# Negated maxima placed on chip instead of by DMA, and linear denominators in one pass, in a four-block transformer kernel

### What does this kernel compute?

```python
# block 1 (LA), 16 heads of 64
Q = sigmoid(x @ W_Q); K = sigmoid(x @ W_K); V = x @ W_V
num = einsum(Q, einsum(K, V)); den = einsum(Q, K.sum(axis=1)) + 1e-08
out = (num / den) @ W_fc                      # then + inputs, layer norm, gamma, beta
# block 3 (WA), 16 heads of 8, offsets 0..64, 96, 128, 192
scores = einsum('bhnd,bhnod->bhno', q, K_all) * scale + pos_bias
alpha = softmax(where(valid, scores, -inf))
out = (einsum(alpha, V_all) * sigmoid(x @ Wgate.T + bgate)) @ Wout.T + bout
# blocks 2 and 4 (FF0, FF1)
h = silu(w1 x) * (w2 x); h = gelu(h1 h); h = gelu(h2 h); w3 h
# each: x = x + layernorm(block(layernorm(x)))
```

### What does the change do?

SP issues the query copies and the key copies of a turn as two separate steps of the list. The placing of the maxima by DMA goes; in its place POOL multiplies the pair of parts with a constant mask into `spread` (128 x 2 x 512), TensorE multiplies that with two constant selectors into a PSUM bank, and VectorE adds the bank to qcat. In the linear part the denominators are computed twice, in rows 0 to 15 and 16 to 31 of each group; VectorE subtracts from the second copy its own rounded value, so that one product spreads both parts, and the denominators of two blocks are computed back to back.

```diff
-                if n >= LAG:
-                    order.append(("denominator", n - LAG))
+                if n > LAG and n % 2:
+                    order += [("denominator", n - LAG - 1), ("denominator", n - LAG)]
...
-                    pe.matmul(ps[:, slot, :], headsel[:, f, :], rden_hi[:, c, :, :].rearrange("p a n -> p (a n)"),
-                              start=True, stop=False)
-                    pe.matmul(ps[:, slot, :], headsel[:, f, :], rden_lo[:, c, :, :].rearrange("p a n -> p (a n)"),
-                              start=False, stop=True).then_inc(spread_mm, 1)
+                    pe.matmul(ps[:, slot, :], headsel[:, f, :], rden_parts[:, c, :, :].rearrange("p a n -> p (a n)"),
+                              start=True, stop=True).then_inc(spread_mm, 1)
...
+                nc.vector.tensor_scalar(rden_top[c], rden[c], low_half[:, 0:1], None, ALU.mult).then_inc(dve_own.sem, dve_own.up())
...
                 for g in range(4):
-                    nc.vector.tensor_copy(rden_hi[32 * g:32 * g + 32, c, g, :],
-                                          rden[c][32 * g:32 * g + 32, :]).then_inc(dve_own.sem, dve_own.up())
-                dve.wait_ge(dve_own.sem, dve_own.count)
-                for g in range(4):
-                    nc.vector.tensor_tensor(rden_lo[32 * g:32 * g + 32, c, g, :], rden[c][32 * g:32 * g + 32, :],
-                                            f32(rden_hi[32 * g:32 * g + 32, c, g, :]), ALU.subtract).then_inc(rden_ready, 1)
+                    own = slice(32 * g, 32 * g + 32)
+                    nc.vector.tensor_tensor(rden_parts[own, c, g, :], rden[c][own, :], f32(rden_top[c][own, :]),
+                                            ALU.subtract).then_inc(rden_ready, 1)
...
-                at(max(begin - 0.3, -1.1 + 0.01 * n), "part", n)
+                at(max(begin - 0.3, -1.1 + 0.01 * n), "part", QUERY, n)
+                at(max(r - 0.96, -0.9) + 0.01 * n, "part", KEY, n)
...
-                at(begin + 0.49, "place", n)
+                at(begin + 0.52 if n else -0.31, "place", n)
+                at(begin + 0.6 if n else -0.22, "settle", n)
...
-            elif what == "place":
-
-                n = step[1]
-                c, g = TURNS[n]
-                sp.wait_ge(negrow_ready, n + 1)
-                for i in range(GH):
-                    for k in range(2):
-                        to = ROWS * i + PARTS * HD + k
-                        sp.dma_start(f32(qcat[to:to + 1, g, span(c)]).rearrange("p (m r) -> p m r", r=QB),
-                                     negrow[k * CH // QB:(k + 1) * CH // QB, n % 2, QB * i:QB * (i + 1)]
-                                     ).then_inc(top_in[n % 2], 16)
...
+            elif step[0] == "place":
+
+                n = step[1]
+                pool.wait_ge(negtop_ready, n + 1)
...
+                nc.gpsimd.tensor_tensor(spread, negpair[:, n % 2, :, :, None].broadcast_to([P, 2, CH // QB, QB]),
+                                        own_query[:, None, None, :].broadcast_to([P, 2, CH // QB, QB]),
+                                        ALU.mult).then_inc(negtop_spread, 1)
...
-                pe.wait_ge(negtop_ready, n + 1)
+                pe.wait_ge(negtop_spread, n + 1)
                 bank_free(pe, step)
-                pe.transpose(ps[0:2 * CH // QB, TR, 0:P], negpair[:, n % 2, :, :].rearrange("p k m -> p (k m)"),
-                             ident[:, :]).then_inc(negtop_mm, 1)
+                for k in range(2):
+                    mm = pe.matmul(ps[:, TR, :], row_of[:, k, :], spread[:, k, :, :].rearrange("p m r -> p (m r)"),
+                                   start=(k == 0), stop=(k == 1))
+                mm.then_inc(negtop_mm, 1)
...
-                nc.scalar.copy(negrow[:, n % 2, :], ps[0:2 * CH // QB, TR, 0:P]).then_inc(negrow_ready, 1)
...
+            elif what == "settle":
+
+                n = step[1]
+                c, g = TURNS[n]
+                dve.wait_ge(negtop_mm, n + 1)
+                nc.vector.tensor_tensor(qcat[:, g, span(c)], f32(qcat[:, g, span(c)]), ps[:, TR, :],
+                                        ALU.add).then_inc(negtop_placed, 1)
```

More of the change, by code:

```diff
@@ L173, in build @@
         headsel = place("headsel", 17 * K, NF, P, dt=F32R)
-        rden_hi, rden_lo = place("rden_hi", 18 * K, NC, 4, P, dt=F32R), place("rden_lo", 19 * K, NC, 4, P, dt=F32R)
+        rden_parts = place("rden_parts", 18 * K, NC, 4, P, dt=F32R)
+        rden_top = [place(f"rden_top{c}", 19 * K + c * P, P, dt=F32R) for c in range(NC)]
+        low_half = place("low_half", 19 * K + NC * P, 1)
         headcol = place("headcol", 20 * K, NF, 32)
@@ L194, in build @@
         negpair = sb("negpair", [P, 2, 2, CH // QB])
-        negrow = place("negrow", 19 * K + 256, 2, P, parts=2 * CH // QB)
+        spread = place("spread", 14 * K, 2, CH // QB, QB, dt=F32R)
+        row_of = place("row_of", 19 * K + 512, 2, P, dt=F32R)
+        own_query = place("own_query", 19 * K + 768, QB)
         rden1 = sb("rden1", [P, TC * 4, 2, 1])
@@ L240, in build @@
         k_apart_in = [sem(f"k_apart_in{k}") for k in range(4)]
-        top_in = [sem(f"top_in{k}") for k in range(2)]
-        tops_mm, top_taken, negtop_ready, negtop_mm, negrow_ready = (sem(s) for s in (
-            "tops_mm", "top_taken", "negtop_ready", "negtop_mm", "negrow_ready"))
+        tops_mm, top_taken, negtop_ready, negtop_spread, negtop_mm, negtop_placed, place_in = (sem(s) for s in (
+            "tops_mm", "top_taken", "negtop_ready", "negtop_spread", "negtop_mm", "negtop_placed", "place_in"))
         probs_mm, prob_ready, pv_mm, ot_copied, back_mm, flat_ready = (sem(s) for s in (
@@ L405, in q_order @@
                 order.append(("project", n))
-                if n >= LAG:
-                    order.append(("denominator", n - LAG))
+                if n > LAG and n % 2:
+                    order += [("denominator", n - LAG - 1), ("denominator", n - LAG)]
                 order += extra.get(n, [])
-            order += [("spread", 0), ("project", N_Q - 2), ("denominator", N_Q - 4), ("spread", 1), ("project", N_Q - 1),
-                      ("denominator", N_Q - 3), ("spread", 2), ("spread", 3), ("denominator", N_Q - 2), ("spread", 4),
-                      ("spread", 5), ("denominator", N_Q - 1), ("spread", 6), ("spread", 7)]
+            order += [("spread", 0), ("project", N_Q - 2), ("spread", 1), ("project", N_Q - 1), ("denominator", N_Q - 4),
+                      ("denominator", N_Q - 3), ("spread", 2), ("spread", 3), ("spread", 4), ("denominator", N_Q - 2),
+                      ("denominator", N_Q - 1), ("spread", 5), ("spread", 6), ("spread", 7)]
             outs = [("out", n) for n in range(N_Q)]
@@ L604, in la_dve @@
             dve.wait_ge(kx_copied, NF // 2)
-            dve.wait_ge(la_const_in, 3 * 16)
+            dve.wait_ge(la_const_in, 4 * 16)
             nc.vector.tensor_tensor(ksum_col, headcol, kx[:, :, D:D + 1].broadcast_to([P, NF, 32]),
@@ L615, in invert @@
                 dve.wait_ge(dve_own.sem, dve_own.count)
-                dve.wait_ge(pool_set, 3)
+                nc.vector.tensor_scalar(rden_top[c], rden[c], low_half[:, 0:1], None, ALU.mult).then_inc(dve_own.sem, dve_own.up())
+                dve.wait_ge(dve_own.sem, dve_own.count)
+                dve.wait_ge(pool_set, 2)
                 for g in range(4):
-                    nc.vector.tensor_copy(rden_hi[32 * g:32 * g + 32, c, g, :],
-                                          rden[c][32 * g:32 * g + 32, :]).then_inc(dve_own.sem, dve_own.up())
-                dve.wait_ge(dve_own.sem, dve_own.count)
-                for g in range(4):
-                    nc.vector.tensor_tensor(rden_lo[32 * g:32 * g + 32, c, g, :], rden[c][32 * g:32 * g + 32, :],
-                                            f32(rden_hi[32 * g:32 * g + 32, c, g, :]), ALU.subtract).then_inc(rden_ready, 1)
+                    own = slice(32 * g, 32 * g + 32)
+                    nc.vector.tensor_tensor(rden_parts[own, c, g, :], rden[c][own, :], f32(rden_top[c][own, :]),
+                                            ALU.subtract).then_inc(rden_ready, 1)
             invert(0)
@@ L851, in attention_order @@
             for n in range(len(TURNS)):
-                begin = 0.44 * n - 1.02
-                at(max(begin - 0.3, -1.1 + 0.01 * n), "part", n)
+                r, begin = n // 2, 0.44 * n - 1.02
+                at(max(begin - 0.3, -1.1 + 0.01 * n), "part", QUERY, n)
+                at(max(r - 0.96, -0.9) + 0.01 * n, "part", KEY, n)
                 for u in range(QBANKS):
@@ L946, in bank_free @@
             if what == "place":
-                pe.wait_ge(negrow_ready, n + 1)
+                pe.wait_ge(negtop_placed, n + 1)
             elif what == "back":
@@ L958, in wa_sp @@
             what = step[0]
-            if what == "part":
-                n = step[1]
+            if what == "part" and step[1] == QUERY:
+                n = step[2]
                 c, g = TURNS[n]
```

(38 more changed lines are left out.)

### Where does the old version spend its time?

The page is one execution under the profiler, slowest core; times in us unless marked ns, Lnnn a source line. Parts: engine busy times, 40 slices in busy tenths (PEclk is TensorE's granted clock), DMA queues, the critical chain, the costliest instruction groups (busy, mean ns, idle before and its releaser), DMA issues.

```text
span 377.3 us, 5327 instructions; the slowest of 8 cores (369.0 to 377.3 us)
## 1 busy us (share of the span) xinstructions
PE 305.1 (81%) x1936; PEld 242.7 (64%) x1936; DVE 196.1 (52%) x663; ACT 158.5 (42%) x256; POOL 88.8 (24%) x90
## 2 busy tenths in 40 slices
PE   0699999998399799687849984992599998979992
PEld 0289865588267577476837872872487766758781
DVE  1630103469777648749654863663163106471865
ACT  2255244500166567342305642431155548553760
POOL 2278200222316105330560000000005400520231
PEclk9999999999879899788557997898599999986996
DMA  6689600000000000013214222116430000000001
GB/s 164 162 235 241 164 3 3 0 2 0 2 0 0 3 0 0 0 35 78 45 25 90 44 49 51 41 28 146 73 106 11 2 0 2 0 2 0 1 28 29
DMA packets 41906, 17.56 MB, mean 47 GB/s; under 512 B 30660, under 2 KB 38808, under 8 KB 41880
## 3 DMA queue, kind: packets, MB, share of 16 engines
q1 hardware_dynamic: 37560, 10.22, 13.0%
q0 software_dynamic: 4032, 6.36, 6.3%
q10 hardware_dynamic: 288, 0.65, 0.6%
HBM read 11.94 MB, written 0.55 MB: 33 GB/s over the span
## 4 chain that ended last, share of the span: by engine, by line
PE 51%; DVE 17%; SPq 9%; issue 6%; POOL 6%; DMA 5%; ACT 4%; ACTq 0%; POOLq 0%; DVEq 0%
SPq L988 6%; PE ps L1084 6%; PE ps L91 4%; PE ps L432 4%; PE ps L1091 4%; PE ps L1110 3%; PE ps L93 3%; PE ps L92 3%; DVE z L349 3%; POOL hid_lo L791 3%; DMA dist<-in_dist 3%; PE ps L1061 3%; POOL rstd L275 3%; DVE stats L256 2%; PE ps L696 2%
## 5 line engine op out<-in xcount | busy, mean ns | idle before, releaser
L1219 DVE CUSTOM_DVE_ANT_0 ps<-ps,bias_q 128x224 f32<-128x224 f32 (+6 forms) x128 | 43.6, 400 | 30.5 <-PE ps L1061 29.9
L1169 ACT ACTIVATE prob<-ps 128x512 f32<-128x512 f32 (+2 forms) x64 | 35.6, 558 | 55.8 <-PE ps L1091 54.2
L695 PE MATMUL ps<-hid_hi,h 128*128 128x512 f32 x128 | 53.4, 417 | 1.3 <-POOL hid_lo L791 1.2
L696 PE MATMUL ps<-hid_lo,h 128*128 128x512 f32 x128 | 52.7, 411 | 0.0
L275 POOL TENSOR_TENSOR rstd<-rstd,minus_half 128x4 f32<-128x4 f32 x18 | 18.6, 1036 | 123.0 <-DVE rstd L262 123.0
L1061 PE MATMUL ps<-kcat,q_apart 128*128 128x224 f32 (+6 forms) x128 | 28.8, 321 | 15.9 <-DMA q_apart<-qcat 12.6
L1061 PEld LDWEIGHTS ps<-kcat,q_apart 128*128 128x128 f32 x128 | 23.1, 223 | 19.4 <-DMA q_apart<-qcat 15.6
L1091 PEld LDWEIGHTS ps<-qcat,k_apart 128*128 128x128 f32 x152 | 27.4, 197 | 11.4 <-issue 6.2
L380 PE MATMUL ps<-ident,xn 128*128 128x128 f32 x32 | 8.6, 374 | 30.2 <-DVE xn L281 25.7
L1091 PE MATMUL ps<-qcat,k_apart 128*128 128x256 f32 (+3 forms) x152 | 27.4, 276 | 5.3 <-DMA qcat<-negrow 5.3
L757 ACT ACTIVATE hid_hi<-ps,ff_scale 128x512 fp32r<-128x512 f32 x32 | 22.2, 695 | 22.2 <-PE ps L696 22.2
(11 more groups left out here) (161 smaller groups left out, 677.5 us busy)
## 6 DMA issues: line engine op xcount, KB each, us to landing
h<-in_L_h1t POOLq DMA_DIRECT2D x2, 1024.0 KB, 12.5
h<-in_L_h2t POOLq DMA_DIRECT2D x2, 1024.0 KB, 13.0
q_apart<-qcat SPq DMA_DIRECT2D x32, 64.0 KB, 2.3
k_apart<-kcat SPq DMA_DIRECT2D x16, 88.0 KB, 2.2
bias_k_lo_raw<-bias_by_distance SPq DMA_DIRECT2D x2, 512.0 KB, 13.5
k_apart<-kcat SPq DMA_DIRECT2D x16, 64.0 KB, 2.1
qcat<-negrow SPq DMA_DIRECT2D x64, 2.0 KB, 1.7
x<-in_x SPq DMA_DIRECT2D x2, 256.0 KB, 7.7
```

Of the source, the lines that this page charges most:

```text
L695: pe.matmul(ps[:, bank, :], w[:, k, o * P:(o + 1) * P], hid_hi[i][src][:, k, :], start=(k == 0), stop=False)
L696: return pe.matmul(ps[:, bank, :], w[:, k, o * P:(o + 1) * P], hid_lo[i][src][:, k, :], start=False, stop=(k == NB - 1))
L1169: nc.scalar.activation(prob[:, k % SLOTS, cols], ps[:, ring_bank(step), cols], ACT.Exp).then_inc(prob_ready, 1)
L1219: nc.vector.tensor_tensor_reduce(out=o, in0=o, in1=backwards(bias_q[:, g, 0:cols]), scale=1.0, scalar=-FAR, op0=ALU.add, op1=ALU.max, accu ...
```

### What were the times without the change?

| | |
|---|---|
| time, median of 3 runs | 377.37 us (375.91 to 379.41) |
| profiled execution | 379.09 us; span of its slowest core 377.3 us, the others 369.0 to 372.8 us |
| busy, share of the span | TensorE 305.1 us (81%), VectorE 196.1 (52%), ScalarE 158.5 (42%), POOL 88.8 (24%) |
| chain that ended last | TensorE 51%, VectorE 17%, SP's queue 9%, of it the copies of maxima (L988) 6% |
| 200 to 235 us | TensorE busy 28.43 us, VectorE 19.93, ScalarE 16.99, POOL 0; granted clock 0.89 |
| 235 to 270 us | TensorE busy 23.34 us, VectorE 17.11, ScalarE 9.40, POOL 0.76; granted clock 0.84 |
| POOL, a tensor_tensor of 128 x 512 | 1289 ns mean (L791) |
| VectorE, a tensor_tensor of 128 x 512 from PSUM | 685 ns mean (L631) |
| POOL's idle time up to 192.03 us | 6.46 us |
| copies of maxima, issue to landing | 1.7 us median, 2.0 KB each; of queries 2.3 us, 64.0 KB |

### What was expected?

SP's issue queue was taken to bound the attention stage, making TensorE wait. The terms 18 - 4 - 2 + 3 gave 15 us, of which 13 were counted, for a forecast of 364 us, range 357 to 371.

### Faster or slower?

New time over old: 0.9513, so faster.

The kernel after takes 358.92 us (median of 4 runs, 357.81 to 359.48) against 377.91 us (375.91 to 379.41) of the kernel before beside it: a ratio of 0.9513, 95% interval 0.9469 to 0.9557, or about 18.4 us less. Of the kernel in experiment 6, three of five executions were slow ones, in which one die's cores ran longer at a lower clock: the fast two took 359.66 and 360.87 us, and its stages are read from cores 4 to 7, since the profiled execution was slow on cores 0 to 3.

The account below looks back on a forecast made before the run.

Parts of the forecast that it names:

- What bounds the attention stage: Attention, about 170 to 312 us: SP's issue queue stops TensorE, 12.6 us for query copies and 5.3 us for maxima.
- Which part of the change frees it: SP's queue in attention: 16 issues a turn become eight and query copies go without the keys, gaining 18 us.
- What the new placing costs: Attention, per turn: two TensorE products for one transpose (4 us over eight turns), VectorE add 0.7 us, POOL product 2.5 us.
- The 2 us taken off for waits on the new chain: Attention: waits on the new chain of POOL, TensorE and VectorE placing the maxima, counted as a loss of 2 us.
- The linear part: Linear part: one product of 0.24 us less per spread, some twelve, paired denominators and a shorter inversion, about 3 us gained.
- a few switches: Linear part: paired denominators save a few switches of precision, within the about 3 us gained there.
- The discount: Whole sum: 13 of 15 us counted, since TensorE's order will meet other waits and one core's trace may overstate them.
- The way to no gain: Attention: TensorE and VectorE stop every turn for POOL's product, well over 2.5 us; 2 us more on eight turns, about 379 us.

Follow-up runs that it names:

- experiment 6: Kernel before with query and key copies apart, query copies issued by POOL, first weights of the last feed-forward loaded after them, maxima still by DMA: 360.87 us against 378.59.

### Why was the prediction right, and where its reason was too simple?

The main cause of the faster time: the copies of queries apart by head no longer come late. They shared SP's in-order queue with key copies, which waited for a round of products to end, and with the copies of maxima, which waited for the maxima and then took 5 us of issues; TensorE waited 12.6 us for query copies in the kernel before and 3.0 us in the kernel after. What shows that it is this: with the query copies moved to a queue of their own (POOL's), the key copies apart and the maxima still placed by DMA, the kernel took 360.87 us against 378.59 us, and the attention 122.5 us against 141.5 (medians of eight cores).

- **What bounds the attention stage: right.** The forecast was that SP's queue, not TensorE's work, stops TensorE there, for about 18 us in waits for query copies and maxima. After the change 3.0 us of these waits are left, SP's queue is off the chain that ended last, and the attention takes 127.6 us instead of 141.5, 13.9 us less.
- **Which part of the change frees it: too simple.** The step said that taking eight issues out of every turn makes the query copies timely, with the split of query and key copies as an aid. Neither does it alone: with the split alone the kernel took 375.78 us against 377.43 (attention 136.3 us), and with the new placing and linear part but joined copies 373.04 us (attention 140.9 us); with both, and the linear part of before, it took 364.68 us against 378.59 (attention 129.3 us). That the forecast came out is in part luck: the split that it counted as an aid was as necessary as the eight issues, and without it the same change, at 373.04 us, lies outside the range of 357 to 371. In the first the query copies stood behind placings that waited up to 12.0 us for ScalarE, in the second behind key copies that waited up to 17.6 us for TensorE (and part of the last copy's delay there was a 1 MB load under way). Where one wait was removed, the one behind it took its place. The trace of before had both: 23.8 us of SP's waits for the maxima and 13.0 us for the end of rounds. By the Trainium skill (DMA: Bandwidth & Descriptors, section Anatomy of one DMA — SWDGE (gpsimd) path), a semaphore wait is served by the issuing sequencer before dispatch; SP's idle time between issues agrees, 8.5 us before one key copy in the kernel before.
- **What the new placing costs: the price was right, its need was not seen.** Two products in place of a transpose, 4 us of TensorE in all: its placing rows come to 6.6 us busy against 2.5 before. POOL's product was estimated at 2.5 us and took 1.91. The 2 us taken off for waits on the new chain were short: TensorE waits 4.1 us for POOL (5.5 to 7.8 on the other cores) and 4.4 us for VectorE's add. The stage still gained 13.9 us where 18 - 4 - 2 = 12 were forecast, because smaller waits went too (for POOL's normalised rows, xn, 3.6 us fell to 0.9, core 4) and the clock, which the sum left out, held better: TensorE's idle time in the attention fell by 11.3 us, and its busy time by 2.9 in spite of the added products, at a granted clock of 0.92 instead of 0.84 (medians of eight cores). The placing by DMA could have stayed, had the query copies had a queue to themselves (360.87 us, above).
- **The linear part: right in direction, low in size.** Some 3 us were forecast, 4.7 measured, the same on every core. Undersized were the paired denominators, "a few switches": ordering them in pairs and nothing else took 2.3 us off up to the first output product, 0.35 us a pair by the rows. The single product in place of two, with its shorter inversion, gave 2.5 us: 1.9 up to that product and 0.6 behind it.
- **The discount: wrong.** Of a sum of 15 us 2 were taken off because other waits might appear and one core's trace might overstate; other waits did appear, but the stages gained more than the sum held (13.9 and 4.7 us), and the total fell by 18.4 us (ratio 0.9513, 0.9469 to 0.9557) instead of 13. The measured 358.92 us lies within the range of 357 to 371.
- **The way to no gain did not occur:** it needed a product on POOL well over 2.5 us and 2 us more of waits on each of eight turns; the product takes 1.91 us, and TensorE waits at most 7.8 us for it in all.

### What carries over to other kernels?

Read an issuing engine's rows for what it waits for, not only for how many issues it has: a copy that is ready stands behind every wait that was put ahead of it. If two kinds of copies with waits stand ahead of it, taking either away may show little (5.2 and 0.7 us of the attention here) and both together more than the two (12 us); a small gain of one part is then no evidence against it. A cheap remedy to try first is to give the urgent copy a queue of its own, which here took more off the attention than the new placing did.

### What did the runs show that was not expected?

The linear part's 4.7 us, on every core, moved the whole kernel by 1.0 us when made alone (ratio 0.997, 0.9931 to 1.0009); with the attention change in place it is the difference between 364.68 and 358.92 us, which were not measured side by side. In the profiled execution of the linear change alone, seven cores lost about 4.5 us in the last feed-forward, where the granted clock was 0.62 to 0.65 over 8 us after a wait of 2.3 us, while one core with the same wait kept 1.00; with the copies split and nothing else it was five cores, in the kernels before and after one each. A saving ahead of such a place may be hidden by it. And 32 copies issued from POOL, about 0.65 us each, together with the placing by DMA, gave an attention of 122.5 us, against 127.6 us with the placing by computation (medians of eight cores). At the same granted clock of 0.92 on core 7 of both, TensorE was busy 105.8 us of it against 109.2, about the price of the added products.
